# Fused attention and mixture-of-experts kernel: a fixed first sparse block, two places for half of the down weights, and GpSimd's additions moved behind its gathers

**Profiler page.** How to read it: one execution, slowest core, us unless ns; L and a number is a source line. 1 busy time by engine, 2 the same in 40 slices (tenths; PEclk the granted TensorE clock), 3 DMA queues, 4 the chain that set the end, 5 groups by cost and what they waited for, 6 DMA issues and landing times.

```text
span 1971.6 us, 30247 instructions; the slowest of 8 cores (1918.2 to 1971.6 us)
## 1 busy us (share of the span) xinstructions
PE 1705.4 (87%) x9704; PEld 826.4 (42%) x9704; DVE 497.3 (25%) x1012; ACT 507.5 (26%) x784; POOL 766.5 (39%) x827
## 2 busy tenths in 40 slices
PE   4878888886589999887799899898989899898996
PEld 2434444443234444433344444344444444343443
DVE  3334343332123332311112112121212112121111
ACT  3536666664112221100111111111111111111110
POOL 2255554441001110232145455354545455454553
PEclk9989999998789999998899999899999999999998
DMA  9999999999999999997662945748284854848112
GB/s 201 182 132 123 112 111 111 112 112 148 196 165 159 162 186 124 117 76 58 190 130 33 246 76 139 171 123 198 46 237 84 230 89 118 190 106 215 34 33 33
DMA packets 105954, 261.47 MB, mean 133 GB/s; under 512 B 55904, under 2 KB 56032, under 8 KB 103728
## 3 DMA queue, kind: packets, MB, share of 16 engines
q0 software_dynamic: 90912, 229.10, 70.0%
q1 hardware_dynamic: 14896, 30.45, 5.5%
HBM read 860.68 MB, written 109.39 MB: 492 GB/s over the span
## 4 chain that ended last, share of the span: by engine, by line
PE 54%; DMA 23%; issue 7%; another core or an unknown queue 6%; DVE 3%; ACT 3%; POOL 3%; DVEq 0%; POOLq 0%; SPq 0%; ACTq 0%
PE ps L590 13%; PE ps L589 12%; PE ps L617 12%; DMA w2v<-w,wvo 8%; DMA out<-xr 7%; DMA w13s<-w13b,wvo 5%; PE ps L485 4%; PE ps L528 3%; ACT al L1058 2%; PE ps L513 2%; PE ps L600 2%; DMA ot<-x 2%; PE ps L659 1%; POOL w2v L367 1%
## 5 line engine op out<-in xcount | busy, mean ns | idle before, releaser
L589 PE MATMUL ps<-w13s,xr 128*128 128x512 bf16 x1248 | 475.8, 381 | 24.2 <-DMA w13s<-w13b,wvo 17.9
L590 PE MATMUL ps<-w13s,xr 128*128 128x512 bf16 x1248 | 474.6, 380 | 1.2 <-issue 1.2
L617 PE MATMUL ps<-w2v,al 128*128 128x512 bf16 x1760 | 407.7, 389 | 78.0 <-DMA w2v<-w,wvo 48.7
L367 POOL DMA_INDIRECT w2v<-w,wvo x312 | 311.5, 998 | 184.2 <-issue 68.1
L812 DVE TENSOR_TENSOR al<-ps,al 128x512 bf16<-128x512 f32 x220 | 152.1, 691 | 684.5 <-ACT al L1066 586.1
L1066 ACT ACTIVATE al<-ps 128x512 bf16<-128x512 f32 x220 | 131.3, 597 | 748.7 <-PE ps L590 572.2
L617 PEld LDWEIGHTS ps<-w2v,al 128*128 128x128 bf16 x1760 | 170.5, 99 | 304.0 <-issue 117.3
L589 PE MATMUL ps<-w13s,al 128*128 128x512 bf16 x512 | 201.4, 393 | 23.4 <-DMA w13s<-w 23.4
L1058 ACT ACTIVATE al<-ps,negm 128x512 bf16<-128x512 f32 (+1 forms) x320 | 188.5, 622 | 71.6 <-PE ps L513 29.5
L590 PE MATMUL ps<-w13s,al 128*128 128x512 bf16 x512 | 200.8, 392 | 0.0
L589 PEld LDWEIGHTS ps<-w13s,xr 128*128 128x128 bf16 x1248 | 122.8, 98 | 155.2 <-issue 28.4
(11 more groups left out here) (122 smaller groups left out, 1396.0 us busy)
## 6 DMA issues: line engine op xcount, KB each, us to landing
w13b<-w POOLq DMA_DIRECT2D x32, 2048.0 KB
ot<-x SPq DMA_DIRECT2D x16, 512.0 KB, 30.9
xr<-x SPq DMA_DIRECT2D x16, 512.0 KB, 14.3
w13s<-w POOLq DMA_DIRECT2D x4, 2048.0 KB, 72.9
out<-xr SPq DMA_DIRECT2D x16, 512.0 KB, 15.5
out<-al POOLq DMA_DIRECT2D x16, 512.0 KB
w2v<-w,wvo POOLq DMA_INDIRECT x312
w2v<-w POOLq DMA_DIRECT2D x8, 512.0 KB, 79.3
```

The costliest lines, as they stand in the source:

```text
L367: e.indirect_dma_start(out=w2_s[:, j * 2048:(j + 1) * 2048], out_offset=None, in_=w2_d[0:NE * 1024, :], in_offset=bass.IndirectOffsetOnAxi ...
L589: e.matmul(ps[cc % 2], xs[:, kc * 128:(kc + 1) * 128], w13[:, w:w + 512], start=kc == 0, stop=kc == KC - 1)
L590: mm = e.matmul(ps[4 + cc % 2], xs[:, kc * 128:(kc + 1) * 128], w13[:, w + 512:w + 1024], start=kc == 0, stop=kc == KC - 1)
L617: mm = e.matmul(ps[6 + hf], eoT[n % 2][:, hc * 128:(hc + 1) * 128], w2_s[:, w:w + 512], start=hc == 0, stop=hc == 15)
```

**Starting point.**

| | before |
|---|---|
| median of 3 runs (lowest to highest) | 1963.01 us (1953.61 to 1993.57) |
| profiled execution, its own time | 1973.16 us |
| its span, slowest core / fastest core | 1971.6 / 1918.2 us |
| granted TensorE clock, mean of the slowest core | 0.962 |
| TensorE matmul busy | 1705.4 us (87%) |
| VectorE / ScalarE / GpSimd busy | 497.3 / 507.5 / 766.5 us |
| software DMA queue | 229.10 MB, 70.0% of 16 engines' span |
| chain that ended last | PE 54%, DMA 23%, issue 7%, another core or an unknown queue 6% |

**Reference program.**

```python
x = x + attention(layernorm(x))     # 8 heads of 128, rotary, causal, softmax
x = x + ffn(layernorm(x))

def ffn(xf):                        # per token, D 1024, H 2048, 8 experts, top 2
    shared = (silu(xf @ sw1) * (xf @ sw3)) @ sw2
    logits = xf @ router_w.T + experts_bias
    rw, sel = top_k(logits, 2); rw = softmax(rw)
    moe = sum over the 2 chosen e of rw[e] * ((silu(xf @ w1[e]) * (xf @ w3[e])) @ w2[e])
    return moe + shared
```

**Change tried.** Block 0 of the sparse part is now always one of expert 0 (its count of blocks is raised to at least 1), so its weights need no index: `w13` is loaded straight from f32 in four pieces, each when slice c of the last shared block is done, and `w2` by eight plain transfers, four of them from shared block 13 on. Only experts 1 to 7 are copied to bf16 (28 transfers in place of 32). The second half of the down weights (pieces 4 to 7) alternates between its old place (odd blocks) and the `ot` buffer, free after attention (even blocks); it is gathered one block ahead, and left out where the expert is that of two blocks before. The order of GpSimd's issues in a sparse block is new, with the addition behind the gathers.

```diff
-    w13b_d = nc.dram_tensor("w13b", [NE * 2 * 128, 16384], BF16).ap()
+    w13b_d = nc.dram_tensor("w13b", [(NE - 1) * 2 * 128, 16384], BF16).ap()
+    w2_o = ot[:, 0:8192]
+    def w2_at(b, hc):
+        return w2_s if b < 0 or hc < 8 or b % 2 else w2_o[:, 0:8192]
+    def w2_off(b, hc):
+        return hc * 1024 if b < 0 or hc < 8 or b % 2 else (hc - 8) * 1024
...
+    def pool_w2first(e, j):
+        if j < 4:
+            e.wait_ge(w2f_pe, 8 * (NSH - 1) + j + 1)
+        else:
+            e.wait_ge(wo_pe, 32)
+        o = w2_off(0, 2 * j)
+        e.dma_start(out=w2_at(0, 2 * j)[:, o:o + 2048],
+                    in_=w2_d[j * 128:(j + 1) * 128, :]).then_inc(l2[j] if j < 4 else l2e[j - 4], 16)
...
+    def pool_g2h(e, lim, b, j):
+        e.wait_ge(w2f_pe, 8 * (NSH + b - 2) + j + 1)
+        o = w2_off(b, 2 * j)
+        e.indirect_dma_start(out=w2_at(b, 2 * j)[:, o:o + 2048], out_offset=None, in_=w2_d[0:NE * 1024, :],
...
-        npc = 0
+        npc = 4
...
+            if n == 13:
+                for j in range(4, 8):
+                    pool_w2first(e, j)
             if n == NSH - 1:
-                e.wait_ge(rt, RT_IDX)
-                e.wait_ge(precast, 16 * NE * 4)
-                pool_g13(e, lim13, 0, 0)
-                pool_g13(e, lim13, 0, 1)
+                for c in range(4):
+                    e.wait_ge(a_pe, 4 * n + c + 1)
+                    e.dma_start(out=w13[:, c * 8192:(c + 1) * 8192],
+                                in_=w13_d[(c // 2) * 128:(c // 2 + 1) * 128, (c % 2) * 8192:(c % 2 + 1) * 8192],
+                                max_dma_last_dim=8192).then_inc(l13[c // 2], 16)
         for n in range(NSH, NBLK):
             b = n - NSH
-            e.wait_ge(a_pe, 4 * n + 1)
-            if b > 0:
-                pool_g2(e, lim2, b - 1, 6)
-                pool_g2(e, lim2, b - 1, 7)
+            if b == 0:
+                e.wait_ge(rt, RT_IDX)
+                e.wait_ge(precast, 16 * 28)
             if b + 1 < NB:
                 pool_g13(e, lim13, b + 1, 0)
-            for j in range(3):
-                pool_g2(e, lim2, b, j)
-            pool_acc(e, limt, n - 1)
+            for j in range(4):
+                if b == 0:
+                    pool_w2first(e, j)
+                else:
+                    pool_g2(e, lim2, b, j)
             e.wait_ge(a_pe, 4 * n + 3)
             if b + 2 < NB:
                 pool_xg(e, limt, b + 2)
-            for j in range(3, 6):
-                pool_g2(e, lim2, b, j)
             if b + 1 < NB:
                 pool_g13(e, lim13, b + 1, 1)
-        pool_g2(e, lim2, NB - 1, 6)
-        pool_g2(e, lim2, NB - 1, 7)
+                for j in range(4, 6):
+                    pool_g2h(e, lim2, b + 1, j)
+            pool_acc(e, limt, n - 1)
+            if b + 1 < NB:
+                e.wait_ge(a_pe, 4 * n + 5)
+                for j in range(6, 8):
+                    pool_g2h(e, lim2, b + 1, j)
         pool_acc(e, limt, NBLK - 1)
...
+        e.tensor_scalar_max(nb[:, 0:1], nb[:, 0:1], 1.0).then_inc(rt, 1)
...
+            if part == 2:
+                e.wait_ge(rt, k)
+                e.memset(sk[:, 0:2], 0.0).then_inc(rt, 1)
+                e.tensor_tensor(sk[:, 2:NB], ea[:, 2:NB], ea[:, 0:NB - 2], ALU.is_equal).then_inc(rt, 1)
+                k += 2
```

More of the change, by code:

```diff
@@ L205, in build_nc @@
     l13 = [sem(f"l13_{i}") for i in range(2)]
-    l2 = [sem(f"l2_{i}") for i in range(8)]
+    l2 = [sem(f"l2_{i}") for i in range(4)]
+    l2e = [sem(f"l2e_{i}") for i in range(4)]
+    l2o = [sem(f"l2o_{i}") for i in range(4)]
     ld_xg = [sem(f"ld_xg{i}") for i in range(2)]
@@ L256, in build_nc @@
     RT_SEL = 15
-    RT_SLOT = 36
-    RT_IDX = 53
+    RT_SLOT = 37
+    RT_IDX = 59
     def steps(h):
@@ L337, in pool_precast @@
     def pool_precast(e, i):
-        e.dma_start(out=w13b_d[i * 64:(i + 1) * 64, :], in_=w13_d[i * 64:(i + 1) * 64, :],
+        e.dma_start(out=w13b_d[(i - 4) * 64:(i - 3) * 64, :], in_=w13_d[i * 64:(i + 1) * 64, :],
                     max_dma_last_dim=8192).then_inc(precast, 16)
@@ L369, in pool_g2 @@
                              bounds_check=lim, oob_is_err=False).then_inc(l2[j], 16)
+    def pool_g2h(e, lim, b, j):
+        e.wait_ge(w2f_pe, 8 * (NSH + b - 2) + j + 1)
+        o = w2_off(b, 2 * j)
+        e.indirect_dma_start(out=w2_at(b, 2 * j)[:, o:o + 2048], out_offset=None, in_=w2_d[0:NE * 1024, :],
+                             in_offset=bass.IndirectOffsetOnAxis(ap=idx2[:, 8 * b + j:8 * b + j + 1], axis=0),
+                             bounds_check=lim, oob_is_err=False).then_inc((l2e, l2o)[b % 2][j - 4], 16)
     def pool_xg(e, lim, b):
@@ L380, in pool_prog @@
         lims = e.to_reg(NB * 128 - 1)
-        lim13 = e.to_reg(NE * 256 - 1)
+        lim13 = e.to_reg((NE - 1) * 256 - 1)
         lim2 = e.to_reg(NE * 1024 - 1)
@@ L583, in pe_a @@
             b = n - NSH
-            e.wait_ge(l13[c // 2], 16 * (b + 1))
+            e.wait_ge(l13[c // 2], 16 * (b + 2))
             e.wait_ge(xt_act, b + 1)
@@ L612, in pe_c @@
                     e.wait_ge(ls2[hc // 2], 16)
+                elif hc < 8:
+                    e.wait_ge(l2[hc // 2], 16 * (n - NSH + 1))
                 else:
-                    e.wait_ge(l2[hc // 2], 16 * (n - NSH + 1))
+                    e.wait_ge((l2e, l2o)[(n - NSH) % 2][hc // 2 - 4], 16 * ((n - NSH) // 2 + 1))
             for hf in range(2):
-                w = hc * 1024 + hf * 512
-                mm = e.matmul(ps[6 + hf], eoT[n % 2][:, hc * 128:(hc + 1) * 128], w2_s[:, w:w + 512],
+                w = w2_off(n - NSH, hc) + hf * 512
+                mm = e.matmul(ps[6 + hf], eoT[n % 2][:, hc * 128:(hc + 1) * 128], w2_at(n - NSH, hc)[:, w:w + 512],
                               start=hc == 0, stop=hc == 15)
@@ L891, in dve_route_pack @@
         e.tensor_reduce(nb, r_c[:, :].rearrange("p (x j) -> p x j", j=16), AX.X, ALU.add).then_inc(rt, 1)
+        e.wait_ge(rt, k + 7)
+        e.tensor_scalar_max(nb[:, 0:1], nb[:, 0:1], 1.0).then_inc(rt, 1)
     def dve_route_cum(e):
-        k = RT_SEL + 7
+        k = RT_SEL + 8
         for sh, src, dst in ((1, nb, ca), (2, ca, cb8), (4, cb8, ca)):
@@ L901, in dve_route_slot @@
     def dve_route_slot(e):
-        k = RT_SEL + 13
+        k = RT_SEL + 14
         sl2 = slot_i[:, :].rearrange("p (t k) -> p t k", k=2)
@@ L936, in dve_route_idx @@
         k += 2
-        for idx, pc, w in ((idx13, pcol13, 2), (idx2, pcol2, 8)):
+        idx13v = idx13[:, :].rearrange("p (b c) -> p b c", c=2)
+        idx2v = idx2[:, :].rearrange("p (b c) -> p b c", c=8)
+        for part, (dst, pc, w, m, off) in enumerate(((idx13v, pcol13, 2, 256.0, -256.0),
+                                                     (idx2v[:, :, 0:4], pcol2[:, 0:4], 4, 1024.0, 0.0),
+                                                     (idx2v[:, :, 4:8], pcol2[:, 4:8], 4, 1024.0, 0.0))):
+            if part == 2:
[3 more added lines that the diff above has]
+                k += 2
             e.wait_ge(rt, k)
-            e.tensor_scalar_mul(eb2, ea, 128.0 * w).then_inc(rt, 1)
+            e.tensor_scalar(eb2, ea, m, off, ALU.mult, ALU.add).then_inc(rt, 1)
             e.wait_ge(rt, k + 1)
@@ L942, in dve_route_idx @@
             e.wait_ge(rt, k + 2)
-            e.tensor_tensor(idx[:, :].rearrange("p (b c) -> p b c", c=w),
-                            eb2.rearrange("p (b o) -> p b o", o=1).broadcast_to([128, NB, w]),
+            e.tensor_tensor(dst, eb2.rearrange("p (b o) -> p b o", o=1).broadcast_to([128, NB, w]),
                             pc.rearrange("p (o c) -> p o c", o=1).broadcast_to([128, NB, w]), ALU.add).then_inc(rt, 1)
```

**Effect.** The kernel now needs 2.7% more time.

The changed kernel took 2026.28 us (median of 5 runs, 2000.38 to 2159.61) against 1963.94 us before (median of 5); the ratio is 1.0271 with a 95% interval of 1.0154 to 1.0387. It is slower, where 66 us less had been forecast; whether by more than 2% the interval leaves open. In some executions of every kernel one die runs at a lower granted clock and the time is some per cent longer (2159.61 us here): the ratios and the mean spans in this document leave such executions out, the medians do not.

The account below looks back on a forecast made before the run. The prediction took TensorE to bound the feed-forward part, losing time in three places to GpSimd's DMA queue. Gains of 18 + 8 + 32 + 8 = 66 us gave 1897 us, range 1855 to 1935.

Parts of the forecast that it names:

- Entry of the sparse part: First sparse block's up weights, 18.19 us stand: loads start a slice earlier without copy or indices, twice the bytes; 8 us gained.
- Change of expert: Seven changes of expert in the sparse part: down pieces 6 and 7, issued too late, come ahead; two thirds, 32 us gained.
- where the queue has slack: After the first sparse block's own weights: the second fetch, 2 MB more per new expert, falls where GpSimd's DMA queue has room.
- Shared blocks: Shared blocks 10 to 12: three stands, 28.4 us, behind 2 MB precasts; four fewer, ending at block 8, gain 18 us.
- The clock: At changes of expert: less standing spares some lowered clock (0.86 granted against 1.00 in one 25 us window), about 8 us.
- The strongest other way: Bytes limit the queue: block 0's f32 loads 20 us, doubled halves 5 us per change, additions behind gathers; 1995 us.

Follow-up runs that it names:

- the down-weight part alone: Changed kernel with first sparse block wholly as in the kernel before, its pieces 4 to 7 gathered behind its up weights: ratio 1.0179 to the kernel before.

**Why the prediction was wrong.**

**Entry of the sparse part: missed, with the sign.** The prediction gave 8 us of gain, since the direct loads of the first sparse block's up weights start a slice earlier, and named the doubled reading without a price of its own. Measured: waits at the entry went from 18.9 to 34.2 us, mean of 8 cores. With the pieces read from a bf16 copy instead, all else but one wait for that copy the same, they are 14.5 us. The DMA engines moved 160 GB/s into SBUF from f32 and 287 GB/s from bf16, both at a full share. Nor did the loads start a slice earlier: GpSimd issues them behind an addition to the output that waits for VectorE, as it did the gathers before. On core 5 the first went out 5.1 us ahead of TensorE's stand before and 5.8 us after, and its weights were there 18.4 us after issue before and 32.8 us after. Rates of both kinds stood in the trace before (windows at 161 to 169 GB/s under down weights, 279 to 426 under up weights). With only the first block changed, the kernel stood at 1.011 of the kernel before.

**Change of expert: the mechanism was half right, and the step "where the queue has slack" was wrong.** The late pieces did cease to be waited for: the down product's DMA waits fell from 48.7 us in the slowest core before to 4.5 us in the slowest core after. But the queue has no slack there. In the change read closely it is full for 60 us before, and for 75 us with the doubled 2 MB. The second fetch of half the down weights at every change of expert, on a queue that is already full there, is the main cause of the measured outcome. With the doubled gathers left out, every issue and wait kept, the kernel stood at 1.002 of the kernel before (0.998 to 1.006), against 1.027 and, in a second comparison, 1.022 with them (other chips). On the chip of the 1.002, a kernel with the doubled gathers and only the first block as before stood at 1.028. Added to that, the pieces issued early lie in front of the next block's up gather. It moves nothing, but its semaphore rises only when its turn comes (a stand of 6.4 us, and one of 3.4 us behind the doubled pieces). With those early pieces issued behind it, all bytes kept, the waits for DMA behind the entry fell from 81.2 us to 48.5, below the 56.2 of the kernel before. That kernel was no faster even so (ratio 1.027): on four of its cores TensorE stood 25 to 80 us for VectorE instead, for a reason that stays open. The prediction had found this very fault in the old order, an empty gather behind real bytes, and did not look for the gather that the new order puts in that place.

**Shared blocks: missed on the core that counts, and the cause it named is not shown.** The prediction took 18 us from three stands of the slowest core, which it put down to additions to the output queued behind 2 MB transfers that copy weights to bf16; with four copies fewer most of it should go. On that core, and on the three others of its die, the stands went: TensorE was busy 114.8 to 130.9 us of the stretch from 780 to 925 us before and 142.3 to 143.8 us after. But cores 0 to 3 were busy 137.4 to 143.7 us before and 134.2 to 140.7 us after. The slowest core after is one of them (core 3), and its chain of waits still stands three times behind an unnamed queue there, 6.62, 6.53 and 6.54 us, though its last such copy had been issued at 769 us. With all 32 copies put back, TensorE was busy 140.4 us of the stretch on average, against 140.3 us with 28 beside it. A gain on one die does not move the slowest of eight cores.

**The clock: wrong in sign.** 8 us of gain were counted from less standing. There was more of it, and in this case TensorE restarts at a granted 0.50 (1.2 GHz) behind a long stand (0.50 in the 5 us in which one of 6.4 us ended, with 4.3 us of it busy). Leaving out cores 2 and 3, which ran 100 us and more at 0.79 to 0.82 in that execution, the mean granted clock of a core was 0.957 to 0.964 before and 0.951 to 0.958 after.

**The strongest other way** named in the prediction was near in kind: f32 loads at the entry and doubled halves at each change, for 1995 us. That time is 1.6% above the kernel before; to more than 2% slower the forecast gave 6%.

**The additions to the output, issued behind the gathers,** cost nothing that the changed kernel's trace shows: TensorE's stands released by VectorE behind the entry are 3.6 us against 5.8 us before. The move was not run by itself.

The parts do not simply add. Against the kernel before, the mean span of the cores rose 11 us for the first block alone (on one chip), and on another 28 us for the down-weight part alone and 31 us for both.

**What to carry to other kernels.**

On a queue that is served in order, an empty transfer costs what lies ahead of it; when gathers are moved forward, look up which small or empty one now stands behind them and who waits for it. Before bytes are doubled for the sake of an earlier start, read the DMA share of the very stretch, not the mean (0.70 here, 1.0 at each change of expert), and price casts by the rate that the trace shows for them. Before an earlier start is counted, look up what the issuing engine still waits for ahead of it. Read the gain of a stand on every core when the metric is the slowest.

**What the runs showed of the hardware.**

Two cores of one die ran at a lower granted clock while fully busy. The kernel after, core 3:

```profile
1000.00:1050.00 50.00, 50.00 (x226) 22.50 (x225) 8.82 (x17) 7.48 (x11) 23.96 (x24) 0.82 0.48 79
1050.00:1100.00 50.00, 50.00 (x225) 22.39 (x224) 8.73 (x17) 6.66 (x11) 25.27 (x24) 0.81 0.64 207
```

and core 0 of the same die and run:

```profile
1000.00:1050.00 50.00, 50.00 (x278) 24.51 (x277) 10.62 (x19) 8.88 (x13) 28.79 (x28) 1.00 0.49 107
```

226 matmuls against 278 in 50 busy us. Core 2 was at 0.82 too and core 1 at 1.00. This is a further part of why cores 2 and 3 ended last in that execution. With only the first block changed, no core showed 0.81 in spite of the same long stand at the entry; a second profiled execution of the same kernel had no core below 0.94 on average between 1000 and 1080 us. What sets it off stays open. The Trainium skill, "TensorE: Matmul & The Clock Gate", section "Seeing it yourself", tells of a peak-current limit that takes a whole die to 13/16 of the clock once three of its cores run dense matmuls. The level agrees with this trace (0.81); that the whole die goes does not, as cores 0 and 1 stayed at 1.00.

With all 8 cores at work, a core's DMA engines moved mostly 159 to 177 GB/s into SBUF when f32 was turned into bf16 on the way, and 279 to 426 GB/s when bf16 was copied, both at a share of 0.87 or more (stretches of 5 us). In two stretches of 15 us at the entry, the same four transfers moved 160 GB/s from f32 (share 1.03) and 287 GB/s from bf16 (share 1.01).

An empty gather was landed 3.7 us after its issue with the queue almost empty, and 19.3 us after it behind real gathers of down weights (core 5 of the kernel after, issued at 1140.94 and 1109.90 us).
